# Gated stage with the inner width cut into five blocks of 128 and a shared rest tile

### Which function is being tuned?

```python
# DIM = 256, HID = 682, DEPTH = 2; x: (8192 rows, 256)
h = shift_token(x)
mu = h.mean(-1, keepdims=True)
var = h.var(-1, keepdims=True)
h = (h - mu) / jnp.sqrt(var + 1e-05) * lg + lb
h = h @ w1 + b1                      # w1: (256, 2 * 682)
a, g = jnp.split(h, 2, axis=-1)
h = a * jax.nn.gelu(g, approximate=False)
x = x + h @ w2 + b2                  # w2: (682, 256)
```

### What does the change do?

The width is cut into five blocks of 128 (640) and a rest of 42. The rest's gate half and value half stand in one weight tile of 106 columns (value half at column 64, the 22 columns between are zero), so that one product gives both. The rest comes first in a chunk. Its gated result is kept as two halves of the chunk's rows, one on partitions 0 to 41 and one on 64 to 105, and its second products read the two row groups alternately. `down` no longer waits for the last gate at its beginning: it starts with the rest, then takes blocks 0 to 3, and waits for the last gate before block 4. `prepare` is cut into `moments` and `normalise`, with one gate between them, and GpSimd's bias addition waits for the normalisation. Loads of w1r, w2r and a single load of w2 replace the six loads of w2; w1 is still loaded whole.

```diff
+FB, REST = HID // P, HID % P
+RG = 64
 def gated(nc, ctx, A, rows, l, ident, mhalf):
     w1 = sb("w1", [P, DH, 2 * HID])
-    w2 = sb("w2", [BJ, NJ, D])
-    b1 = sb("b1", [BJ, 2, NJ])
+    w1r = sb("w1r", [P, DH, RG + REST])
+    w2 = sb("w2", [P, FB, D])
+    w2r = sb("w2r", [RG + REST, D])
+    b1 = sb("b1", [P, 2, FB + 1])
...
-    hid = sb("ghid", [BJ, NJ, CH])
+    hid = sb("ghid", [P, FB, CH])
+    hidr = sb("ghidr", [RG + REST, CH // 2])
...
             load_h(0)
+            sp.wait_ge(s_pad, 1)
+            for f in range(DH):
+                for at, col in ((0, HID + FB * P), (RG, FB * P)):
+                    sp.dma_start(w1r[:, f, at:at + REST],
+                                 A["L0_ffn_w1"][l, f * P:(f + 1) * P, col:col + REST]).then_inc(s_w1l, 16)
...
+            def up_rest(c):
+                if c == 0:
+                    pe.wait_ge(s_w1l, 16 * 3 * DH)
+                else:
+                    pe.wait_ge(s_hid, (FB + 1) * c - 1)
+                pe.wait_ge(s_hT, c + 1)
+                k = (FB + 1) * c % 2
+                for f in range(DH):
+                    ins = pe.matmul(p_a[k][0:RG + REST, :], w1r[:, f, :], hT[:, f, :], start=(f == 0), stop=(f == DH - 1))
+                ins.then_inc(s_w1, 1)
+
             def up(c, j):
...
+                n = (FB + 1) * c + 1 + j
+                if n > 1:
+                    pe.wait_ge(s_hid, n - 1)
+                for dst, o in ((p_g[n % 2], HID), (p_a[n % 2], 0)):
                     for f in range(DH):
-                        ins = pe.matmul(dst[0:n, :], w1[:, f, o + j * BJ:o + j * BJ + n], hT[:, f, :], start=(f == 0),
+                        ins = pe.matmul(dst[:], w1[:, f, o + j * P:o + (j + 1) * P], hT[:, f, :], start=(f == 0),
                                         stop=(f == DH - 1))
                 ins.then_inc(s_w1, 1)
 
             def down(c):
...
-                pe.wait_ge(s_hid, NJ * (c + 1))
+                pe.wait_ge(s_hid, (FB + 1) * c + 1)
+                for q in range(2):
+                    for at, j0 in ((0, q), (RG, 2 + q)):
+                        pe.matmul(p_y[:, j0 * D:(j0 + 1) * D], hidr[at:at + REST, q * P:(q + 1) * P], w2r[at:at + REST, :],
+                                  start=(q == 0), stop=False, skip_group_check=True)
+                pe.wait_ge(s_hid, (FB + 1) * c + FB)
                 for half in range(2):
-                    if c > 0:
-                        pe.wait_ge(s_y, 2 * c + half - 1)
-                    for j0 in (2 * half, 2 * half + 1):
-                        for j in range(NJ):
-                            n = BLK[j]
-                            ins = pe.matmul(p_y[:, j0 * D:(j0 + 1) * D], hid[0:n, j, j0 * P:(j0 + 1) * P], w2[0:n, j, :],
-                                            start=(j == 0), stop=(j == NJ - 1))
+                    for js in (range(FB - 1), range(FB - 1, FB)):
+                        if half == 0 and js[0] > 0:
+                            pe.wait_ge(s_hid, (FB + 1) * (c + 1))
+                        for j0 in (2 * half, 2 * half + 1):
+                            for j in js:
+                                ins = pe.matmul(p_y[:, j0 * D:(j0 + 1) * D], hid[:, j, j0 * P:(j0 + 1) * P], w2[:, j, :],
+                                                start=False, stop=(j == FB - 1), skip_group_check=True)
                     ins.then_inc(s_w2, 1)
...
+            def gate_rest(c):
...
+                for q, at in enumerate((0, RG)):
+                    cols = slice(q * CH // 2, (q + 1) * CH // 2)
+                    ins = dve.scalar_tensor_tensor(out=hidr[at:at + REST, :], in0=p_a[k][RG:RG + REST, cols],
+                                                   scalar=b1[0:REST, 0, FB:FB + 1], in1=gg[k][0:REST, cols], op0=ALU.add,
+                                                   op1=ALU.mult)
+                ins.then_inc(s_hid, 1)
...
             for c in range(NC):
-                for j in range(3):
-                    gate(c, j)
+                gate_rest(c)
+                gate(c, 0)
                 if c + 1 < NC:
-                    prepare(c + 1)
-                for j in range(3, NJ):
+                    moments(c + 1)
+                gate(c, 1)
+                if c + 1 < NC:
+                    normalise(c + 1)
+                for j in range(2, FB):
                     gate(c, j)
...
         def _(pool):
             for c in range(NC):
                 if c + 1 < NC:
                     rsqrt(c + 1)
+                    pool.wait_ge(s_norm, c + 2)
                 pool.wait_ge(s_r[c % 2], 16 * (c // 2 + 1))
```

More of the change, by code:

```diff
@@ L1161, in gated @@
     st, mv, rstd = sb("gst", [P, CT, 6]), sb("gmv", [P, CT, 2]), sb("grstd", [P, CT])
-    gg = [sb(f"gg{k}", [BJ, CH]) for k in range(2)]
-    hid = sb("ghid", [BJ, NJ, CH])
+    gg = [sb(f"gg{k}", [P, CH]) for k in range(2)]
+    hid = sb("ghid", [P, FB, CH])
+    hidr = sb("ghidr", [RG + REST, CH // 2])
     p_tr = ps("p_tr", DH * CH)
@@ L1166, in gated @@
     p_y = ps("p_y", CT * D)
+    s_pad = sem("g_pad")
     s_w1l, s_w2l, s_b1l, s_ln, s_b2l = (sem("g_" + n) for n in ("w1_loads", "w2_loads", "b1_loads", "ln_loads", "b2_load"))
@@ L1187, in _ @@
             load_h(1)
-            for j in range(NJ):
-                n = BLK[j]
-                sp.dma_start(w2[0:n, j, :], A["L0_ffn_w2"][l, j * BJ:j * BJ + n, :]).then_inc(s_w2l, 16)
+            for at in (0, RG):
+                sp.dma_start(w2r[at:at + REST, :], A["L0_ffn_w2"][l, FB * P:HID, :]).then_inc(s_w2l, 16)
+            sp.dma_start(w2[:], A["L0_ffn_w2"][l, 0:FB * P, :].rearrange("(j p) d -> p j d", p=P)).then_inc(s_w2l, 16)
             for c in range(NC):
@@ L1212, in turn @@
                 ins.then_inc(s_tr, 1)
-            def up(c, j):
[L1215 to L1222, removed]
+            def up_rest(c):
[8 more added lines that the diff above has]
+                ins.then_inc(s_w1, 1)
+            def up(c, j):
+                n = (FB + 1) * c + 1 + j
+                if n > 1:
+                    pe.wait_ge(s_hid, n - 1)
+                for dst, o in ((p_g[n % 2], HID), (p_a[n % 2], 0)):
                     for f in range(DH):
-                        ins = pe.matmul(dst[0:n, :], w1[:, f, o + j * BJ:o + j * BJ + n], hT[:, f, :], start=(f == 0),
+                        ins = pe.matmul(dst[:], w1[:, f, o + j * P:o + (j + 1) * P], hT[:, f, :], start=(f == 0),
                                         stop=(f == DH - 1))
@@ L1229, in down @@
                 if c == 0:
-                    pe.wait_ge(s_w2l, 16 * NJ)
-                pe.wait_ge(s_hid, NJ * (c + 1))
-                for half in range(2):
-                    if c > 0:
-                        pe.wait_ge(s_y, 2 * c + half - 1)
-                    for j0 in (2 * half, 2 * half + 1):
-                        for j in range(NJ):
-                            n = BLK[j]
-                            ins = pe.matmul(p_y[:, j0 * D:(j0 + 1) * D], hid[0:n, j, j0 * P:(j0 + 1) * P], w2[0:n, j, :],
-                                            start=(j == 0), stop=(j == NJ - 1))
+                    pe.wait_ge(s_w2l, 16 * 3)
+                else:
+                    pe.wait_ge(s_y, 2 * c)
+                pe.wait_ge(s_hid, (FB + 1) * c + 1)
[4 more added lines that the diff above has]
+                pe.wait_ge(s_hid, (FB + 1) * c + FB)
+                for half in range(2):
+                    for js in (range(FB - 1), range(FB - 1, FB)):
[5 more added lines that the diff above has]
+                                                start=False, stop=(j == FB - 1), skip_group_check=True)
                     ins.then_inc(s_w2, 1)
@@ L1243, in _ @@
             for c in range(NC):
-                for j in range(NJ):
+                up_rest(c)
+                for j in range(FB):
                     up(c, j)
@@ L1256, in _, with moments @@
             b1f = A["L0_ffn_b1"][l].unsqueeze(1)
-            for j in range(NJ):
+            for j in range(FB + 1):
                 for q in (1, 0):
-                    n, at = BLK[j], q * HID + j * BJ
+                    n, at = min(P, HID - j * P), q * HID + j * P
                     act.dma_start(b1[0:n, q, j:j + 1], b1f[at:at + n, :]).then_inc(s_b1l, 16)
             act.dma_start(b2[:], A["L0_ffn_b2"][l:l + 1, :].to_broadcast([P, D])).then_inc(s_b2l, 16)
-            act.wait_ge(s_b1l, 32 * NJ)
+            act.wait_ge(s_b1l, 32 * (FB + 1))
             for c in range(NC):
[L1264 to L1269, removed]
+                for j in (FB, *range(FB)):
+                    n = (FB + 1) * c + (j + 1) % (FB + 1)
+                    k = n % 2
+                    if n > 1:
+                        act.wait_ge(s_hid, n - 1)
+                    act.wait_ge(s_w1, n + 1)
+                    if j == FB:
+                        ins = act.activation(gg[k][0:REST, :], p_a[k][0:REST, :], ACT.Gelu, bias=b1[0:REST, 1, FB:FB + 1])
+                    else:
```

(37 more changed lines are left out.)

### What does the profiler show before the change?

The page is one execution under the profiler, slowest core; times in us unless marked ns, Lnnn a source line. Parts: engine busy times, 40 slices in busy tenths (PEclk is TensorE's granted clock), DMA queues, the critical chain, the costliest instruction groups (busy, mean ns, idle before and its releaser), DMA issues. The chain is left out here.

```text
span 6300.0 us, 79281 instructions
## 1 busy us (share of the span) xinstructions
PE 5312.0 (84%) x26028; PEld 3095.1 (49%) x26028; DVE 4383.5 (70%) x8780; ACT 2837.5 (45%) x6006; POOL 3317.7 (53%) x1922
## 2 busy tenths in 40 slices
PE   6777777777748999998999899999979998996878
PEld 2222222222215666665555466666645555554755
DVE  4999999999996777776333377777743336663348
ACT  5777767767744555554111255555521112331233
POOL 5989989899884444443001244444410005775424
PEclk8888888878869999999999999999999999998988
DMA  5445555555521111111111111111111115443855
GB/s 127 122 117 136 126 129 125 118 133 128 127 72 58 47 43 45 41 47 53 40 50 41 45 35 35 34 32 35 33 53 41 50 34 184 137 136 98 221 173 189
DMA packets 501131, 549.84 MB, mean 87 GB/s; under 512 B 71781, under 2 KB 401381, under 8 KB 496628
## 3 DMA queue, kind: packets, MB, share of 16 engines
q1 hardware_dynamic: 459140, 522.51, 30.7%
q10 hardware_dynamic: 13936, 20.08, 1.0%
q0 software_dynamic: 27648, 2.19, 0.4%
HBM read 395.60 MB, written 218.35 MB: 97 GB/s over the span
## 5 line engine op out<-in xcount | busy, mean ns | idle before, releaser
L616 POOL TENSOR_TENSOR db<-durep,brep 128x2048 f32<-128x2048 f32 x256 | 1160.1, 4532 | 175.5 <-DVE p_h L523 161.5
L1096 POOL TENSOR_TENSOR rn<-n,mhalf 128x16 f32<-128x16 f32 x128 | 374.8, 2928 | 1078.2 <-DVE n L1054 1078.2
L466 ACT ACTIVATE p_h<-dlrep,am 128x512 f32<-128x512 f32 x1024 | 703.8, 691 | 204.4 <-DVE hh L534 168.7
L321 PE MATMUL p_acc<-hh,fold 128*32 128x512 f32 x2048 | 355.2, 773 | 490.9 <-DVE hh L534 490.7
L523 DVE TENSOR_TENSOR_SCAN p_h<-p_h,hlast,db 128x512 f32<-128x512 f32 x576 | 715.4, 1271 | 0.0
L1269 ACT ACTIVATE gg<-p_g,b 114x512 f32<-114x512 f32 x192 | 131.9, 687 | 975.6 <-PE p_a L1224 975.5
L1337 POOL TENSOR_TENSOR grstd<-grstd,mhalf 128x4 f32<-128x4 f32 x32 | 32.6, 1018 | 1020.1 <-DVE grstd L1284 1020.1
L938 ACT ACTIVATE probT<-p_t 128x512 f32<-128x512 f32 x256 | 152.8, 597 | 817.4 <-PE p_t L855 817.4
L534 DVE TENSOR_TENSOR hh<-p_h,crep 128x512 f32<-128x512 f32 x768 | 511.5, 666 | 0.0
L800 PE MATMUL p_qk<-wqkv,hT 128*128 128x512 f32 x1024 | 486.1, 598 | 2.5 <-DVE rot_sin L1048 1.6
L1801 POOL DMA_INDIRECT dispatched<-xe,idx x384 | 395.4, 1030 | 130.7 <-issue 113.8
(11 more groups left out here) (251 smaller groups left out, 11840.3 us busy)
## 6 DMA issues: line engine op xcount, KB each, us to landing
dlrep<-delta_rows SPq DMA_DIRECT2D x256, 256.0 KB
durep<-drive_rows SPq DMA_DIRECT2D x256, 256.0 KB
ew<-in_L_ffn_w SPq DMA_DIRECT2D x192, 176.0 KB
brep<-bc_rows SPq DMA_DIRECT2D x64, 256.0 KB
crep<-bc_rows SPq DMA_DIRECT2D x64, 256.0 KB
delta_rows<-dl SPq DMA_DIRECT2D x64, 256.0 KB
drive_rows<-du SPq DMA_DIRECT2D x64, 256.0 KB
hx<-stream SPq DMA_DIRECT2D x256, 64.0 KB, 1.9
```

Of the source, the lines that this page charges most:

```text
L321: ins = pe.matmul(p_acc[32 * j:32 * j + 32, :], fold[:], hh[s % 2][:, j], start=False, stop=(g == NG - 1), skip_group_check=True)
L466: act.activation(p_h[:, (i % BANKS) * CH:(i % BANKS + 1) * CH], dlrep[use % 2][:, j], ACT.Exp, scale=am[:, q, j, g:g + 1]).then_inc(s_ex, 1)
L616: pool.tensor_tensor(out=db[s % 2][:], in0=durep[use % 2][:], in1=brep[c % 2][:, g:g + 1, :].to_broadcast([P, 4, CH]), op=ALU.mult).then_i ...
L1096: pool.tensor_tensor(out=rn[k][:], in0=n2[k][:], in1=mhalf[:], op=ALU.pow).then_inc(s_rn, 1)
```

### What were the times without the change?

| | before |
|---|---|
| median of 3 runs | 6300.85 us |
| lowest, highest | 6299.04, 6303.58 us |
| the profiled execution | 6301.98 us |
| its span | 6300.0 us |
| mean granted TensorE clock | 0.923 |
| PE busy | 5312.0 us (84%) |
| VectorE busy | 4383.5 us (70%) |
| ScalarE busy | 2837.5 us (45%) |
| GpSimd busy | 3317.7 us (53%) |

### Faster or slower?

The kernel now needs 3.1% less time.

The kernel after took 6107.2 us (median of 8 runs, 6104.39 to 6118.78), the kernel before, beside it, 6302.82 us (8 runs, 6299.04 to 6312.62). The ratio is 0.969 with a 95% interval of 0.968 to 0.9701: 195.6 us less, about 3.1%. The profiled execution took 6114.31 us with a span of 6112.6 us and a mean granted clock of 0.924 (before 0.923).

What follows compares the result with a forecast made beforehand. TensorE was taken to set the pace in the gated stage. Saving 6.0 us times 32 chunks is 190 us; with perhaps 1.5 us delay per layer start, 6301 - 187 gives about 6114 us, range 6092 to 6145.

Steps and rivals of the forecast that it cites:

- steady work: TensorE in the gated stage: about 32 us a chunk before, 18.9 + 1.0 + 1.0 + 8.9 = 29.8 us after.
- all waits go: Gated stage: no TensorE waits left; normalisation over some 14 us into the chunk, gate 2 about 1 us before block 4.
- the 1.88 us wait: TensorE before the first product's last block: 1.88 us behind VectorE's normalisation, 3.32 us long beside GpSimd's bias addition.
- the 0.75 us before the second product: TensorE ahead of the second product: 0.75 us, also put down to waiting behind VectorE's long normalisation.
- the slower records behind the wait: Last block's products after the wait: four records take 2.79 us against 1.88; without idle time they go too.
- the rest's second products: Eight second-product records for the rest: pairs on alternating row groups overlap, about 1.0 us instead of 1.8.
- four small loads ahead of w1: Start of each layer: these loads delay it by perhaps 1.5 us.
- The way to the other side: TensorE, almost without gaps, stays at the slow records' pace: 45 us a chunk, about 6590 us; chance of slower 0.015.
- The milder way: Rest's row groups do not overlap and half of the waits stay: about 6160 us; no chance of its own given.

### Why was the prediction right?

The main cause of the 195.6 us: in the gated stage TensorE sets the pace, and the new order of work takes away every time in which it stood still in a chunk (41.6 us of 572.0 us in the first layer before, none of 475.1 us after), and the slower clock behind it. With the old blocks and only the new order the kernel gained 125.1 us (6303.96 to 6178.82 us); with the new blocks and the old order it gained 63.4 us. The two add up to 188.5 us of the 195.6 us, so about two thirds of the gain are order and one third is tiling. Put the other way, the new blocks on top of the new order took the kernel from 6178.82 to 6107.2 us, 71.6 us.

- Forecast: TensorE is the bound, and its steady work falls from about 32 to 29.8 us a chunk. Measured: 29.65 us a chunk in the kernel after, with TensorE busy 475.07 of 475.10 us. With the old blocks and no waits the chunk was 31.84 us. The two 512-column products less are 1.72 us of the difference; the rest of it is in the second product.
- Forecast: all waits go, since gate 2, which sets free the buffers of block 4, comes about 1 us before they are wanted. That held, with 1.7 us to spare; the normalisation was over 11.6 us into the chunk (from 3068.86 to 3080.47) and not 14. TensorE's idle time in the first layer's stretch went from 41.6 us to none.
- Forecast: the long normalisation beside GpSimd's bias addition is behind the 1.88 us wait. True, and shown by moving nothing but the addition: the normalisation fell from 3.33 to 1.38 us, the wait to 0.1 us, and the kernel gained 82.0 us. The forecast did not say that moving the statistics ahead is enough by itself: that alone gained 90.4 us with a normalisation of still 3.12 us, and with the addition put back beside it the changed kernel took 6109.85 us against 6107.2. The gains of the two do not add.
- Forecast: the 0.75 us before the second product is a wait behind the long normalisation as well. That part was wrong, though the time went as forecast: with the normalisation at 1.38 us the 0.75 us stayed. It is the Gelu (3070.65 to 3071.34) and the gate (3071.37 to 3072.12) of the last block, which the second product had to see through; beginning the second product with the finished blocks covers them. A kernel that has this besides both cures of the normalisation took 34.8 us less than with the statistics moved alone.
- Forecast: the slower records behind the wait go with it. They did. The forecast showed them at one chunk and gave no rate; in the kernel before, consecutive chunks of 36.69 and 35.00 us take turns, so they cost 0.85 us a chunk in the mean and not the 1.8 us of the chunk that was shown. The sum was made from the 572 us stretch as a whole, so this did not reach it.
- Forecast: the rest's second products take 1.0 us instead of 1.8, because they alternate between row groups. The size was right (1.07 us) and the reason was not: with both products of one row group ahead of both of the other they took 1.07 us as well, and the kernel 6109.43 us. What makes records on 42 rows start in pairs is open.
- Forecast: four small loads ahead of w1 delay each layer's start by 1.5 us. They did not. From the first load's issue to the first product it was 13.50 us before (2960.65 to 2974.15) and 13.03 us after (2965.40 to 2978.43). In the second layer it was 13.93 us before (4615.23 to 4629.16) and 13.55 us after (4523.74 to 4537.29). At each of these starts TensorE's first product waited for VectorE's turned rows, and not for a load. That is 3 us too much in the sum; the chunk, 29.65 us and not 29.8, gives another 5 us. The forecast of 6114 us is 7 us above the median.
- The way to the other side, that TensorE without gaps runs slow all through, did not come: the granted clock in the stretch rose from 0.98 to 1.00.
- The milder way, with the row groups not overlapped and half of the waits left, was given as 6160 us. By the forecast's own figures (0.8 us and half of 3.75 us a chunk, on top of 6114 us) it would be about 6200 us.

### What carries over to other kernels?

A short wait of the engine that sets the pace is best traced to what another engine does in program order just ahead of releasing it. If two edits shorten that same stretch, time each alone: here either one alone gained 82 to 90 us, and with the statistics moved and everything else of the new kernel in place, the bias addition's move made no difference that can be measured (6109.85 us without it, 6107.2 with it). When an inner width doesn't divide, full blocks with the rest's two halves packed in one weight tile save whole products (here 2 of 24), and a product that accumulates over blocks can start with those that are ready and wait for the last one late (about 1.0 us a chunk here).

### What did the runs show of the hardware?

GpSimd's addition holds up VectorE's normalisation, and is not held up by it. In each of these traces the addition had started first; the other way round does not occur in them. In the kernel before, the row of VectorE that the window cuts off behind its first operation, and the addition beside it:

```profile
3097.82 2.36 DVE L1289 TENSOR_SCALAR ghn<-gh,gmv,grstd 128x256 f32<-128x256 f32 x1 [1.20 <-POOL grstd L1337]
```

```profile
3097.69 2.34 POOL L1345 TENSOR_TENSOR gr<-gr,b 128x1024 f32<-128x1024 f32 x1
```

The first of four operations lasts until 3100.18, just behind the addition's end at 3100.03, while all four together take 1.38 us when alone; the addition takes 2.34 us in either case. The Trainium skill, page "SBUF — State Buffer", section "Who interferes with whom", says that VectorE in its two-port modes and GpSimd share a port pair, which the one that issues first holds for its whole instruction while the other blocks fully, and that a `tensor_scalar` can enter such a mode. The trace agrees: the first operation took 2.36 us and ended 0.15 us behind the addition. In which mode it ran, no trace shows.

TensorE's clock fell after a gap of 1.88 us in one chunk of the kernel before, and not after the same gap in the next. Granted clock is the third number from the end:

```profile
3063.10:3065.10 2.00, 0.19 (x1) 0.00 (x0) 2.00 (x6) 0.69 (x1) 0.24 (x1) 1.00 0.00 0
3065.10:3067.70 2.60, 2.53 (x4) 1.00 (x5) 0.67 (x2) 0.00 (x0) 0.00 (x0) 0.71 0.00 0
3067.70:3070.40 2.70, 2.70 (x6) 1.01 (x5) 0.00 (x0) 0.00 (x0) 0.00 (x0) 0.65 0.00 0
3101.87:3105.39 3.52, 3.52 (x8) 1.47 (x9) 0.60 (x1) 0.00 (x0) 0.00 (x0) 1.00 0.02 5
```

Of 1.00 (2.4 GHz) it was 0.71 and 0.65 in the mean over the last block, so part of it ran at 1.2 GHz, and the block took 1.7 us longer. Such chunks (36.7 us) and those without (35.0 us) took turns in both layers; with the new blocks and the old order, the longer ones were seven of eleven in the first layer and ten of fourteen in the second. Why one gap of this length is followed by the slower clock and another is not, these runs don't show. A gap of 0.75 us alone, in the kernels with only the normalisation mended, was never followed by it (granted clock 1.00 from 3000 to 3440 us and from 4660 to 5090 us in both), and the chunks without gaps ran at 1.00 too.
